# Scores of later key tiles added onto the PSUM bank as products with differences of key tiles

### Which function is being tuned?

```python
q = jnp.concatenate([q[:, :, :1, :], _rope(q[:, :, 1:, :])], axis=2)
k = jnp.concatenate([k[:, :, :1, :], _rope(k[:, :, 1:, :])], axis=2)
dots = jnp.einsum('bhqd,bhkd->bhqk', q, k) * SCALE
attn = jax.nn.softmax(dots, axis=-1)
out = jnp.einsum('bhqk,bhkd->bhqd', attn, v)
```

### What was edited?

After the maximum's products of a pair are done, the keys of tiles 3, 2 and 1 are replaced in place by their difference from the tile before (`differ`, VectorE). ScalarE rounds these 384 columns of the keys again into `qk_hi` (`round_dk`), and the low part is formed from the differences (`low_qk`). For key tile 0 the scores begin with the product with the negated maximum; for tiles 1 to 3 no bank is started afresh and no maximum's product is made: three products with the difference are added onto what the bank holds, which are the scores of the tile before.

```diff
+            def round_dk(j):
+                act.wait_ge(dk_left, j + 1)
+                act.wait_ge(max_mm, 4 * j + 4)
+                a.activation(qk_hi[:, j % 3, 1, P:N], qk[:, j % 2, 1, P:N], ACT.Copy).then_inc(dk_done, 1)
...
+            round_dk(0)
             high_weights(2)
             high_weights(3)
             lay_max(0)
...
+                if 0 <= n + 1 < PAIRS:
+                    round_dk(n + 1)
                 if 0 <= n + 2 < PAIRS:
                     round_qk(n + 2)
...
+            def differ(j):
+
+                dve.wait_ge(hi_done, j + 1)
+                for kt in range(KT - 1, 0, -1):
+                    here, there = (qk[:, j % 2, 1, i * P:(i + 1) * P] for i in (kt, kt - 1))
+                    ins = v.tensor_tensor(here, here, there, ALU.subtract)
+                ins.then_inc(dk_left, 1)
+
             def low_qk(j):
-                dve.wait_ge(hi_done, j + 1)
+                dve.wait_ge(dk_done, j + 1)
...
+            differ(0)
             for qt in range(KT):
                 maxima(0, qt)
             low_qk(0)
...
             maxima(1, 2)
+            differ(1)
...
+                    if kt == 3 and 0 <= n + 2 < PAIRS:
+                        differ(n + 2)
...
             def scores(n, kt):
...
+                if kt == 0:
+                    for h in range(2):
+                        t_.matmul(st_ps[:, h, :], ones_r[halves(h), :], negm[halves(h), n % 2, :], start=True, stop=False)
                 for h in range(2):
-                    t_.matmul(st_ps[:, h, :], lo[halves(h), 1, ks], hi[halves(h), 0, :], start=True, stop=False)
+                    t_.matmul(st_ps[:, h, :], lo[halves(h), 1, ks], hi[halves(h), 0, :], start=False, stop=False, skip_group_check=kt > 0)
                 for h in range(2):
-                    t_.matmul(st_ps[:, h, :], hi[halves(h), 1, ks], lo[halves(h), 0, :], start=False, stop=False)
+                    t_.matmul(st_ps[:, h, :], hi[halves(h), 1, ks], lo[halves(h), 0, :], start=False, stop=False, skip_group_check=kt > 0)
                 for h in range(2):
-                    t_.matmul(st_ps[:, h, :], hi[halves(h), 1, ks], hi[halves(h), 0, :], start=False, stop=False)
-                for h in range(2):
-                    ins = t_.matmul(st_ps[:, h, :], ones_r[halves(h), :], negm[halves(h), n % 2, :], start=False, stop=True)
+                    ins = t_.matmul(st_ps[:, h, :], hi[halves(h), 1, ks], hi[halves(h), 0, :], start=False, stop=True, skip_group_check=kt > 0)
                 ins.then_inc(st_mm, 1)
```

More of the change, by code:

```diff
@@ L269, in sandwich_program @@
         hi_done = sem("hi_done")
+        dk_left = sem("dk_left")
+        dk_done = sem("dk_done")
         lo_done = sem("lo_done")
```

### What does the profiler show before the change?

The page is one execution under the profiler, slowest core; times in us unless marked ns, Lnnn a source line. Parts: engine busy times, 40 slices in busy tenths (PEclk is TensorE's granted clock), DMA queues, the critical chain, the costliest instruction groups (busy, mean ns, idle before and its releaser), DMA issues.

```text
span 1088.5 us, 18890 instructions
## 1 busy us (share of the span) xinstructions
PE 1023.0 (94%) x5997; PEld 571.5 (53%) x5997; DVE 715.6 (66%) x1296; ACT 604.0 (55%) x956; POOL 708.9 (65%) x507
## 2 busy tenths in 40 slices
PE   4799999999999999999999999999999999988795
PEld 3455555545555555545555555555555444357785
DVE  4766666666766676757666776667566877267464
ACT  5356555665556555664566555655555455556453
POOL 5556655585688657765778557856776577645454
PEclk9899999999999999999999999999999999999898
DMA  5222222222242233222322232212322241367672
GB/s 149 54 51 61 60 67 73 56 55 54 70 138 61 60 72 97 50 58 53 99 60 61 67 77 75 61 45 66 90 61 60 59 120 42 100 200 205 196 206 78
DMA packets 80102, 91.57 MB, mean 84 GB/s; under 512 B 36086, under 2 KB 55290, under 8 KB 80008
## 3 DMA queue, kind: packets, MB, share of 16 engines
q1 hardware_dynamic: 76712, 81.91, 30.2%
q0 software_dynamic: 3296, 8.46, 2.1%
HBM read 44.56 MB, written 12.67 MB: 53 GB/s over the span
## 4 chain that ended last, share of the span: by engine, by line
PE 74%; POOL 6%; ACT 5%; issue 5%; DVE 3%; DMA 3%; SPq 3%; POOLq 0%; ACTq 0%; DVEq 0%
PE bank L1262 19%; PE st_ps L1245 8%; PE bank L1286 5%; PE bank L1277 5%; PE mx_ps L1222 5%; PE st_ps L1251 5%; PE st_ps L1247 5%; PE st_ps L1249 5%; PE bank L1187 2%; PE bank L1189 2%; PE bank L1188 2%; POOL rows L601 2%; ACT probs L742 2%; POOL qk L556 2%; PE bank L1213 2%
## 5 line engine op out<-in xcount | busy, mean ns | idle before, releaser
L951 DVE TENSOR_REDUCE mxp<-mx_ps 128x2 fp32r<-128x1024 f32 x254 | 310.6, 1223 | 252.4 <-PE mx_ps L1222 251.2
L561 POOL TENSOR_TENSOR psums<-probs 128x1024 f32<-128x1024 f32 x128 | 308.9, 2413 | 193.8 <-PE bank L1277 171.8
L742 ACT ACTIVATE probs<-st_ps 128x1024 f32<-128x1024 f32 x256 | 261.7, 1022 | 281.5 <-PE st_ps L1251 281.3
L1262 PE MATMUL bank<-probs,vals 128*64 128x512 f32 x1024 | 248.0, 605 | 0.0
L556 POOL TENSOR_TENSOR qk<-rope_c,rope_w 128x1024 f32<-128x1024 f32 x64 | 152.4, 2381 | 16.1 <-DMA rope_w<-rope_s 16.0
L1245 PE MATMUL st_ps<-qk_hi,qk_lo 64*128 64x512 f32 x512 | 128.1, 497 | 8.6 <-ACT probs L742 8.6
L1245 PEld LDWEIGHTS st_ps<-qk_hi,qk_lo 64*128 64x128 f32 x512 | 47.8, 183 | 143.1 <-issue 126.9
L1262 PEld LDWEIGHTS bank<-probs,vals 128*64 128x64 f32 x1024 | 62.1, 136 | 110.4 <-issue 103.9
L568 POOL TENSOR_TENSOR onorm<-osb,rden 128x512 f32<-128x512 f32 x63 | 83.3, 1322 | 54.4 <-PE bank L1286 54.4
L1222 PE MATMUL mx_ps<-qk_hi 64*128 64x512 f32 x508 | 103.3, 400 | 9.4 <-ACT qk_hi L730 6.1
L937 DVE TENSOR_TENSOR rope_s<-bank,cs 128x512 f32<-128x512 f32 x126 | 86.3, 685 | 29.5 <-PE bank L1189 26.3
(11 more groups left out here) (194 smaller groups left out, 1451.2 us busy)
## 6 DMA issues: line engine op xcount, KB each, us to landing
rope_w<-rope_s SPq DMA_DIRECT2D x256, 128.0 KB, 2.3
rden<-rden_row SPq DMA_DIRECT2D x126, 128.0 KB, 2.9
vals<-in_w1x SPq DMA_DIRECT2D x39, 259.0 KB, 3.0
rows_in<-rows SPq DMA_DIRECT2D x39, 194.0 KB, 2.8
rows<-fill SPq DMA_DIRECT2D x15, 194.0 KB, 2.8
xraw<-in_x SPq DMA_DIRECT2D x8, 256.0 KB, 2.9
xq<-in_x SPq DMA_DIRECT2D x8, 256.0 KB, 2.9
w2s<-in_w2t SPq DMA_DIRECT2D x8, 256.0 KB, 3.6
```

What stands on the lines that cost most here:

```text
L561: g.tensor_tensor(psums[:, half, :, :], probs[:, n % 2, 2 * half, :, :], probs[:, n % 2, 2 * half + 1, :, :], ALU.add).then_inc(pool_sum, 1)
L742: a.activation(probs[:, n % 2, kt, :, :], st_ps[:, :, :], ACT.Exp, scale=SCALE).then_inc(exp_done, 1)
L951: v.tensor_reduce(mxp[:, j % 2, qt, 0:P:DH], ps[:, :, :], AX.X, ALU.max).then_inc(max_read, 1)
L1262: ins = t_.matmul(o_ps[halves(h), :], vals[:, b % 2, kt, c0:c0 + DH], probs[:, n % 2, kt, h, :], start=(kt == 0), stop=(kt == KT - 1))
```

### What were the times without the change?

| what | value |
| --- | --- |
| median of 3 runs | 1,089.91 us (1,088.22 to 1,091.03) |
| profiled execution's own time | 1,090.26 us, span 1,088.5 us |
| busy over the span | TensorE 94%, VectorE 66%, ScalarE 55%, GpSimd 65% |
| TensorE busy from 100 to 880 us | 774.48 of 780.00 us, granted clock 1.00 |
| copy of 128x512 on ScalarE (L719) | 597 ns |
| exponential of 128x1024 (L742) | 261.7 us in all, 1,022 ns each |

### What was predicted before the run?

The prediction took TensorE to bound the kernel where the change acts (busy 774.48 of 780 us). Its sum was 1,089.9 - 44 (products left out) + 2 (late exponentials and the start) = 1,048 us, range 1,042 to 1,056.

### Faster or slower?

The kernel now needs 2.4% more time.

The whole change takes 1,116.38 us (median of 4, 1,113.5 to 1,118.91) against 1,089.72 us: ratio 1.0239, 95% interval 1.0214 to 1.0263. It was forecast at 1,048 us; it is 26.7 us slower than before.

A forecast was written before the change was run, and what follows sets the result against it.

The forecast's parts named there:

- what is added goes to engines with room: Second rounding, 0.5 us a pair, fits ScalarE (busy 55%); three subtractions, 0.5 to 0.9 us, fit VectorE (busy 66%).
- The rival that was named: TensorE waits every pair for subtraction then rounding, 0.9 + 0.5 us: 90 us less 44 gives 1,136 us; slower: chance 0.03.
- the whole saving of 192 steps on TensorE's own chain: Three maximum's-product steps dropped in each of 64 pairs, 192 x 0.23 = 44 us, all saved on TensorE's chain.
- 2 us for late exponentials and the start: Taken off the saving: late exponentials in pairs with extra ScalarE work (some 0.2 us each), and difference and rounding before first scores.
- The step of a maximum's product: On TensorE, two heads' products with the negated maximum run side by side; such a step takes 0.23 us.
- the tight place: Exponential of the third key tile: next scores start 0.39 us after its end, and that distance stays.

### Why the forecast of 1,048 us was wrong

**Main cause.** The change was slower because its three subtractions per pair, with both inputs in SBUF, stood still while GpSimd worked on large tensors. They took 1,005 ns each on average (182.9 us in all), though three of them together take 0.68 us when GpSimd does no such work; beside GpSimd's operations over 512 or 1,024 columns the three took 2.36 to 5.66 us. With one-input copies of the same columns in the same place and order, the kernel took 1,066.6 us instead of 1,116.4: 49.8 us, more than the 26.7 us by which it was slower than before. With the subtractions left out altogether it took 1,062.5 us.

**How it reached TensorE.** Behind the subtractions stand VectorE's next read of the maximum and, through the added second rounding on ScalarE, the next pair's rounding; TensorE's product for the maximum needs both. Between 100 and 880 us TensorE stood 33.7 us before that product in the changed kernel and 1.6 us in the kernel before. With one-input copies it was 11.7 us. The stretch from 100 to 880 us after the change and with the copies (length, then busy us of TensorE, its weight loads, VectorE, ScalarE and GpSimd; the third value from the right is the granted clock), and the product's line with the copies (busy us, mean ns, idle before it):

```profile
100.00:880.00 780.00, 736.59 (x4010) 363.56 (x4010) 655.75 (x968) 459.51 (x657) 534.15 (x318) 0.99 0.27 66
...
100.00:880.00 780.00, 759.88 (x4204) 380.37 (x4201) 578.16 (x1010) 479.19 (x684) 555.26 (x334) 1.00 0.29 71
...
L1244 PE MATMUL mx_ps<-qk_hi 64*128 64x512 f32 x446 | 90.1, 398 | 11.7 <-ACT qk_hi L732 7.6 <-DVE mxp L969 4.1
```

In that stretch a pair of heads took TensorE 13.90 us busy and 0.82 us standing after the change (736.59 and 43.41 us over 424/8 = 53 pairs), and 13.63 and 0.36 us with the copies (759.88 and 20.12 us over 446/8 pairs). The difference, 0.73 us x 64 = 47 us, is about the 49.8 us measured. Some 29 us of it are standing and 17 us longer busy time, of which the granted clock (0.99 against 1.00) explains only a part; the rest was not traced. ScalarE's path alone doesn't carry the loss: with the second rounding left out and the subtractions kept the kernel took 1,145.9 us.

**The step that failed first: "what is added goes to engines with room".** The forecast took VectorE's load as an average (66%), estimated the three subtractions from their column count at 0.5 to 0.9 us a pair, and put nothing into its sum for anyone waiting for them. Undisturbed they do take 0.68 us; in the kernel they took 2.9 us a pair (182.9/64). The engine had room on average, but not when GpSimd was at work, which was busy 65%, often with several operations of 1.3 to 2.4 us one behind another. The profile before had a sign of it. The low part, the one large VectorE operation there with two inputs in SBUF, averaged 1,292 ns although undisturbed ones took 1.18 us; the rotary products, with one input in PSUM, and the reads of the maxima did not stretch. The Trainium skill, page "SBUF — State Buffer", section "Who interferes with whom", says "A DVE instruction with two SBUF inputs contends with a GpSimd instruction that reads SBUF" and that one with at most one such input, outside the two-port modes, does not. The runs agree for GpSimd's operations over 512 or 1,024 columns: 1,005 ns against 277 for the same columns in the same place, and rotary products of 680 ns before and after. Beside an operation of GpSimd over 128x8, six triples of subtractions kept their 0.68 to 0.69 us.

**The rival that was named** (TensorE waits for subtraction and rounding in every pair, 1,136 us) came near the measured 1,116 us, but by another path. It let TensorE wait out 0.9 us of subtraction and 0.5 us of rounding in every pair. The subtractions took 2.9 us a pair, of which only a part reached TensorE, and the rounding by itself cost nothing: with the rounding kept and the subtractions left out the kernel took 1,062.5 us, without both 1,063.2.

**The saving was mis-sized as well: 27 us, not 44.** The forecast put the whole saving of 192 steps on TensorE's own chain. With only the products left out (neither subtractions nor second rounding), TensorE's busy time per pair fell as forecast, from 774.48/54.25 = 14.28 us to 760.75/56 = 13.58, 0.69 us or 44 us over 64 pairs. But its standing time rose from 0.10 to 0.34 us a pair, 16 us over 64. The claim that all of the saving lies on TensorE's own chain is the step that failed. The groups of TensorE in that kernel, 100 to 880 us (busy us, mean ns, idle before and who ended it):

```profile
L1264 PE MATMUL st_ps<-qk_hi,qk_lo 64*128 64x512 f32 x448 | 106.2, 470 | 5.7 <-ACT probs L749 5.7
L1237 PE MATMUL mx_ps<-qk_hi 64*128 64x512 f32 x448 | 90.4, 398 | 10.9 <-ACT qk_hi L732 6.1 <-DVE mxp L966 4.8
...
L1262 PE MATMUL st_ps<-negm,ones_r 64*128 64x512 f32 x112 | 27.9, 493 | 2.6 <-ACT probs L749 2.6
```

In the kernel before, the same waits were 3.9 us for exponentials, 1.6 for the rounding and none for the maximum's read. A TensorE that is done earlier meets engines whose work did not get shorter. The forecast had allowed 2 us for late exponentials and the start; the saving fell short by 17.

**What held.** The step of a maximum's product did cost 0.23 us; adding onto the bank cost nothing by itself; the exponentials, which the forecast held for the tight place, stayed a small wait of TensorE (8.4 us in the stretch after the change, 3.9 before).

**What stays open.** The time doesn't follow from the sum of the subtractions' lengths. Moved to the middle of a pair they took 79.4 us in all instead of 182.9, and the kernel took 1,134.0 us instead of 1,116.4; one-input copies there took 1,090.0. At the end of a pair the copies gave 1,066.6, so the middle costs 23 us by its order, and the subtractions 44 us more. Of these 44 us, from 100 to 880 us, about half is TensorE standing (0.95 us a pair with the subtractions, 0.61 with the copies) and half longer busy time (14.13 and 13.77 us) at a lower granted clock (0.97 and 1.00). That shorter subtractions cost so much there because less time is to spare before the next read of the maximum is argued, not shown. In that kernel, and in the one without the second rounding, stops of TensorE were followed by stretches at the lower clock: over the span 0.958 to 0.963 and 0.961 to 0.967 was granted, against 0.967 to 0.982 after the change. Without the second rounding the subtractions and low parts together were 35 us longer than in the whole change; why that order lengthens them was not found.

### What carries over to other kernels?

When work moves to VectorE, look beside the busy share at where its inputs lie and what GpSimd does at that time: an operation with two inputs in SBUF was held up by GpSimd's operations here (up to 5.66 us for three that need 0.68), a reduction with a single input and a product with one input in PSUM were not. A single input is no safeguard by itself: with only the products left out, a cast of 128x4 took 2.08 us beside GpSimd's sum of exponentials, and 0.17 us in the kernel before, where it met no such operation. Several short instructions can be held up one after the other, if GpSimd starts between them; one longer instruction in their place was not measured. And when the engine that bounds the kernel gets shorter by 0.7 us a pair, check how much of that each of the others can follow; here 16 of the 44 us came back as waiting.

### What did the runs show of the hardware that was not expected?

Subtractions that began before GpSimd still lost: at 532.00 us the first of three started, GpSimd started at 532.18, and the three took 2.88 us. That was with the subtractions moved to the middle of a pair. The other way round GpSimd waits too: in the same kernel one of its sums of exponentials, begun at 549.45 us beside a low part that had begun at 549.14 and kept its 1.18 us, took 3.12 us. On average these sums took 2,597 ns there against 2,413 before, and 2,630 with one-input copies in the same place, so that average can't be put down to the subtractions. A stop of TensorE of 2.20 us was followed by some 4.5 us below the full clock, in which eight products with the values took 2.87 us instead of 1.94.
